# Layer 3's layer norm moved from the activations into the weights and behind the product, in a four-layer graph kernel

**Trace summary.** The page is one execution under the profiler, slowest core; times in us unless marked ns, Lnnn a source line. Parts: engine busy times, 40 slices in busy tenths (PEclk is TensorE's granted clock), DMA queues, the critical chain, the costliest instruction groups (busy, mean ns, idle before and its releaser), DMA issues. The chain is left out here.

```text
span 298.9 us, 8081 instructions; the slowest of 8 cores (283.2 to 298.9 us)
## 1 busy us (share of the span) xinstructions
PE 275.0 (92%) x2095; PEld 255.9 (86%) x2095; DVE 217.4 (73%) x1055; ACT 210.6 (70%) x798; POOL 92.0 (31%) x211
## 2 busy tenths in 40 slices
PE   5799999999999999999999968998999989969774
PEld 4599998999898999999999957898999988968653
DVE  2489999999898998898999853455555557661852
ACT  1579897998899999999988753654646544527631
POOL 4245434447464644353443210000000003022630
PEclk9689999999999999999999995999999999979968
DMA  5987001211100000000000000000000000000002
GB/s 131 220 220 180 3 1 37 50 27 43 27 4 0 3 4 0 4 0 4 0 3 1 2 1 1 2 0 6 19 2 22 0 14 10 0 3 3 0 18 60
DMA packets 18911, 8.45 MB, mean 28 GB/s; under 512 B 4373, under 2 KB 18856, under 8 KB 18856
## 3 DMA queue, kind: packets, MB, share of 16 engines
q1 hardware_dynamic: 17892, 7.35, 10.2%
q10 hardware_dynamic: 964, 0.46, 0.6%
HBM read 6.37 MB, written 1.05 MB: 25 GB/s over the span
## 5 line engine op out<-in xcount | busy, mean ns | idle before, releaser
L1114 PE MATMUL bank<-xa_s,w_t 128*128 128x128 f32 x384 | 68.9, 287 | 0.7 <-DVE pre_s L855 0.3
L1114 PEld LDWEIGHTS bank<-xa_s,w_t 128*128 128x128 f32 x384 | 57.7, 200 | 2.3 <-DVE pre_s L855 0.8
L491 POOL TENSOR_TENSOR zw_s<-z_s,w_s 128x128 f32<-128x128 f32 x64 | 29.2, 456 | 67.4 <-ACT z_s L588 67.2
L1114 PE MATMUL bank<-w_s,w_t 128*128 128x128 f32 x258 | 43.9, 293 | 0.0
L1114 PEld LDWEIGHTS bank<-w_s,w_t 128*128 128x128 f32 x258 | 33.8, 191 | 1.5 <-DVE w_s L869 0.2
L602 ACT ACTIVATE h_a<-x_res,rs_a 128x128 f32<-128x128 f32 x64 | 30.8, 482 | 5.2 <-DVE rs_a L822 5.2
L700 ACT ACTIVATE r<-bank 128x128 f32<-128x128 f32 x40 | 11.1, 278 | 31.2 <-PE bank L1114 31.2
L849 DVE SCALAR_TENSOR_TENSOR hn_s<-bank,bcol,r_s 128x128 f32<-128x128 f32 x64 | 22.3, 349 | 11.1 <-ACT r_s L579 6.5
L1114 PE MATMUL bank<-m_s,w_t 128*128 128x128 f32 x126 | 27.3, 299 | 0.1
L457 POOL TENSOR_TENSOR rs_a<-rs_a,mhalf 128x2 f32<-128x2 f32 x32 | 25.6, 799 | 2.5
L1157 PE MATMUL bank<-pick,h_a 128*128 128x128 f32 x128 | 25.2, 280 | 0.0
(11 more groups left out here) (193 smaller groups left out, 760.7 us busy)
## 6 DMA issues: line engine op xcount, KB each, us to landing
x_res<-in_x_dram SPq DMA_DIRECT2D x15, 256.0 KB, 6.8
adj_s<-in_adj_dram SPq DMA_DIRECT2D x4, 128.0 KB, 7.2
adjn_scr<-low_s SPq DMA_DIRECT2D x1, 512.0 KB, 4.1
out_dram<-o_s SPq DMA_DIRECT2D x4, 128.0 KB, 2.1
h_own<-h_rows SPq DMA_DIRECT2D x24, 16.0 KB, 1.8
x_res<-in_x_dram SPq DMA_DIRECT2D x2, 128.0 KB, 3.5
w<-in_L_gnn_W_dram SPq DMA_DIRECT2D x2, 128.0 KB, 2.2
w_nat<-in_L_gnn_W_ih_dram ACTq DMA_DIRECT2D x1, 192.0 KB, 4.9
```

Of the source, the lines that this page charges most:

```text
L491: g_.tensor_tensor(zw_s[:, :], z_s[:, :], w_s[:, t % 2, :], ALU.mult).then_inc(zo_done, 1)
L1114: return mm(out_, l, r, start=start, stop=True, skip_group_check=True)
```

**Starting point.**

| what | value |
|---|---|
| time, median of 3 runs (lowest to highest) | 300.64 us (299.71 to 300.79) |
| profiled execution, its own time | 300.87 us |
| span of its slowest core (core 3) | 298.9 us (the 8 cores: 283.2 to 298.9) |
| busy over the span of core 3 | PE 92%, DVE 73%, ACT 70%, GpSimd 31% |
| first product of layer 1's last states, start | 264.30 us |
| first residual sum of layer 2 (`x3`), start | 274.75 us |
| last output tile written by DVE, start | 295.40 us |

**Reference program.**

```python
h = jnp.maximum(_layernorm(x, axis=-1), 0.0); x = x + layer0_gru_over_64_steps(h, adj)
h = jnp.maximum(_layernorm(x, axis=-1), 0.0); x = x + layer1_chain_over_nodes(h, adj)
h = jnp.maximum(_layernorm(x, axis=-1), 0.0); x = x + L2(h, adj)
h = jnp.maximum(_layernorm(x, axis=-1), 0.0); x = x + L3(h, adj)

def L2(x, adj):
    aggregated = jnp.einsum('bnm,bmd->bnd', adj, x)
    h = jax.nn.relu(((1.0 + eps) * x + aggregated) @ W1 + b1)     # 128 -> 256
    return h @ W2 + b2                                            # 256 -> 128

def L3(x, adj):
    h = layer_norm(x, ln_gamma, ln_beta)                          # eps 1e-5
    agg = jnp.einsum('bij,bjh->bih', adj, h)
    return x + relu(agg @ W_rel + b_rel + h @ W_root)
```

**Modification.** The centring of the inner norm and gamma go into the weights: with C the matrix that subtracts the mean of the rows, `wrc` = C diag(gamma) [W_rel, W_root], made once on the chip. Beta and both biases become `bias_rows`, two rows, which a product with two-row tiles (`sum_rows`, the adjacency's row sums and ones) puts into the bank of the last product (`constants`). The outer norm gives h3 = relu(x - mean) without rstd; one scale with the rstd of both norms stands behind `rel_root` (`scale_y`), with the variance of h3 taken with an epsilon scaled by the outer variance. The fold runs in rounds 64 to 71 of layer 0's pipeline, its constants are set in round 12. The bias b2 is added by GpSimd ahead of `x3` in place of transposed products on PE; the residual x + h3 is made by GpSimd for pairs 0 and 1. The steps of all engines are reordered, and `keep_busy` before the aggregation goes from 8 to 2 products.

```diff
                              (wrr[:, 0, :], d["L3_gnn_W_rel"]), (wrr[:, 1, :], d["L3_gnn_W_root"]),
-                             (b2_col[:, :], d["L2_gnn_b2"].rearrange("(p a) -> p a", a=1)),
-                             (brel_bc[:, :], d["L3_gnn_b_rel"].partition_broadcast(P)),
+                             (b2_bc[:, :], d["L2_gnn_b2"].partition_broadcast(P)),
+                             (brel_row[:, :], d["L3_gnn_b_rel"].rearrange("(a p) -> a p", a=1)),
...
+            def fold_constants(t):
+                if t == FOLD_AT - 52:
+                    g_.memset(avg[:, :], -1.0 / P).then_inc(s_fold0, 1)
+                    g_.memset(beta_at[:, :], 0.0).then_inc(s_fold0, 1)
+                    g_.memset(second_row[:, 0:1], 0.0).then_inc(s_fold0, 1)
+                    g_.memset(second_row[:, 1:2], 1.0).then_inc(s_fold0, 1)
+                    g_.memset(dsum[:, 4, :], 1.0).then_inc(s_fold0, 1)
...
             def r3(i):
 
                 def step(p):
-                    mv, rs = two(mv3[:, i, :, :], p), two(rs3[:, i, :, :], p)
-                    pool.wait_ge(q_mv[i], 2 * p + 2)
-                    g_.tensor_tensor(rs[:, :, 0:1], mv[:, :, 1:2], epsc[:, 0:2].rearrange("p (a b) -> p a b", b=1),
-                                     ALU.add).then_inc(q_ve[i], 1)
+                    rs = two(rs3[:, i, :, :], p)
                     pool.wait_ge(q_ve[i], p + 1)
                     g_.tensor_tensor(rs[:, :, 1:2], rs[:, :, 0:1], mhalf[:, 0:2].rearrange("p (a b) -> p a b", b=1),
                                      ALU.pow).then_inc(q_rs[i], 1)
                 return step
 
+            def x2_b2(p):
+                pool.wait_ge(q_h2, 2 * p + 2)
+                g_.tensor_tensor(x_two(p), x_two(p), b2_bc[:, :].rearrange("p (a n) -> p a n", a=1).to_broadcast([P, 2, P]),
+                                 ALU.add).then_inc(q_x2b, 1)
+
+            def x3h(p):
+                pool.wait_ge(q_rs[1], p + 1)
+                pool.wait_ge(q_h3, 2 * p + 2)
+                g_.tensor_tensor(two(rh3_s, p), two(h3_s, p), two(rs3[:, 1, :, 1:2], p).to_broadcast([P, 2, P]),
+                                 ALU.mult).then_inc(q_rh3, 1)
+                pool.wait_ge(q_rh3, p + 1)
+                g_.tensor_tensor(x_two(p), x_two(p), two(rh3_s, p), ALU.add).then_inc(q_x3h, 1)
+
+            pool.wait_ge(s_wload3, 16 * NW3)
             rstd2, rstd3, rstd_h3 = r3(0), r3(1), r3(2)
-            in_order([(rstd2, 0), (rstd2, 1), (rstd2, 2), (rstd2, 3), (rstd3, 0), (rstd3, 1), (rstd_h3, 0), (rstd3, 2),
-                      (rstd3, 3), (rstd_h3, 1), (rstd_h3, 2), (rstd_h3, 3)])
+            in_order([(rstd2, 0), (rstd2, 1), (rstd2, 2), (x2_b2, 0), (rstd2, 3), (x2_b2, 1), (x2_b2, 2), (x2_b2, 3),
+                      (rstd3, 0), (rstd_h3, 0), (rstd3, 1), (x3h, 0), (rstd_h3, 1), (rstd3, 2), (x3h, 1), (rstd_h3, 2),
+                      (rstd3, 3), (rstd_h3, 3)])
...
+            def fold_weights(t):
+                if t == FOLD_AT:
+                    act.wait_ge(s_wload3, 16 * NW3)
+                    act.wait_ge(s_wt_sb, 10)
+                    a.activation(wrr_g[:, :, :].rearrange("p c n -> p (c n)"), wrr[:, :, :].rearrange("p c n -> p (c n)"), ACT.Copy,
+                                 scale=bcol[:, 14:15]).then_inc(s_gamma, 1)
+                i = t - FOLD_AT - 4
+                if 0 <= i < NP:
+                    act.wait_ge(s_rows_ps, i + 1)
+                    a.activation(two(sum_rows, i).rearrange("p g n -> p (g n)"), bPrep[0:2, 0:2 * P], ACT.Copy).then_inc(s_rows, 1)
...
-            def norm_relu(i, tile, done):
-
-                def step(p):
-                    act.wait_ge(q_nm[i], p + 1)
-                    for g in (2 * p, 2 * p + 1):
-                        a.activation(tile[:, g, :], x_of(g), ACT.Relu, bias=rs3[:, i, g, 2:3], scale=rs3[:, i, g, 1:2]).then_inc(done, 1)
-                return step
+            def norm2(p):
+                act.wait_ge(q_nm[0], p + 1)
+                for g in (2 * p, 2 * p + 1):
+                    a.activation(h2_s[:, g, :], x_of(g), ACT.Relu, bias=rs3[:, 0, g, 2:3], scale=rs3[:, 0, g, 1:2]).then_inc(q_h2, 1)
+
+            def centred3(p):
+                act.wait_ge(q_nm[1], p + 1)
+                for g in (2 * p, 2 * p + 1):
+                    a.activation(h3_s[:, g, :], x_of(g), ACT.Relu, bias=rs3[:, 1, g, 2:3]).then_inc(q_h3, 1)
 
             def copy_agg(p):
                 act.wait_ge(q_agp, 2 * p + 2)
@@ -752,21 +798,21 @@
                     a.activation(hid_s[:, p, c, :], (banks[1], banks[7])[p % 2][:, 2 * c * P:2 * (c + 1) * P], ACT.Relu,
                                  bias=bcol[:, 12 + c:13 + c]).then_inc(q_his, 1)
 
-            def turn_g(p):
-                act.wait_ge(q_n3p, p + 1)
-                a.activation(flat(two(g3_s, p)), banks[3][:, 0:2 * P], ACT.Identity,
-                             bias=bcol[:, 15:16], scale=bcol[:, 14:15]).then_inc(q_g3, 1)
-
-            def copy_y1(p):
+            def copy_g(p):
+                act.wait_ge(q_h3p, p + 1)
+                a.activation(flat(two(g3_s, p)), banks[3][:, 0:2 * P], ACT.Copy).then_inc(q_g3, 1)
+
+            def scale_y(p):
                 act.wait_ge(q_y1p, p + 1)
-                a.activation(two(y1_s, p), banks[4 + p % 2][:, :].rearrange("p (j c n) -> p j c n", j=2, c=2)[:, :, 0, :],
-                             ACT.Copy).then_inc(q_y1, 1)
-
-            norm2, norm3 = norm_relu(0, h2_s, q_h2), norm_relu(1, h3_s, q_h3)
+                act.wait_ge(q_rs[2], p + 1)
+                for j in range(2):
+                    a.activation(y_s[:, 2 * p + j, :, :].rearrange("p c n -> p (c n)"), banks[4 + p % 2][:, 2 * j * P:2 * (j + 1) * P], ACT.Copy,
+                                 scale=rs3[:, 2, 2 * p + j, 1:2]).then_inc(q_y1, 1)
+
             in_order([(norm2, 0), (norm2, 1), (copy_agg, 0), (norm2, 2), (copy_agg, 1), (norm2, 3), (hidden, 0),
-                      (hidden, 1), (copy_agg, 2), (hidden, 2), (copy_agg, 3), (norm3, 0), (hidden, 3), (norm3, 1),
-                      (turn_g, 0), (norm3, 2), (copy_y1, 0), (norm3, 3), (turn_g, 1), (copy_y1, 1), (turn_g, 2),
-                      (turn_g, 3), (copy_y1, 2), (copy_y1, 3)])
+                      (hidden, 1), (copy_agg, 2), (hidden, 2), (copy_agg, 3), (centred3, 0), (hidden, 3), (copy_g, 0),
+                      (centred3, 1), (scale_y, 0), (copy_g, 1), (centred3, 2), (scale_y, 1), (copy_g, 2),
+                      (centred3, 3), (scale_y, 2), (copy_g, 3), (scale_y, 3)])
...
+            def fold_weights(t):
+                if t == FOLD_AT:
+                    dve.wait_ge(s_fold0, 5)
+                    dve.wait_ge(s_wt_sb, 10)
+                    v.tensor_copy(beta_at[:, 0:4:3], bcol[:, 15:16].to_broadcast([P, 2])).then_inc(s_gamma, 1)
+                if t == FOLD_AT + 2:
+                    dve.wait_ge(s_fold_ps, 1)
+                    v.tensor_tensor(wrc[:, :, :].rearrange("p c n -> p (c n)"), wrr_g[:, :, :].rearrange("p c n -> p (c n)"),
+                                    bPrep[:, 0:2 * P], ALU.add).then_inc(s_fold, 1)
+                    v.tensor_copy(bias_rows[:, :], bPrep[0:2, 2 * P:3 * P]).then_inc(s_fold, 1)
...
-            def nm3(i):
+            def var_eps(i):
                 def step(p):
-                    mv, rs = two(mv3[:, i, :, :], p), two(rs3[:, i, :, :], p)
-                    dve.wait_ge(q_rs[i], p + 1)
-                    v.scalar_tensor_tensor(out=rs[:, :, 2:3], in0=mv[:, :, 0:1], scalar=-1.0, in1=rs[:, :, 1:2],
-                                           op0=ALU.mult, op1=ALU.mult).then_inc(q_nm[i], 1)
+                    dve.wait_ge(q_mv[i], 2 * p + 2)
+                    v.tensor_scalar(two(rs3[:, i, :, 0:1], p), two(mv3[:, i, :, 1:2], p), LN_EPS, None, ALU.add).then_inc(q_ve[i], 1)
                 return step
+
+            def mean_rstd2(p):
+                dve.wait_ge(q_rs[0], p + 1)
+                v.scalar_tensor_tensor(out=two(rs3[:, 0, :, 2:3], p), in0=two(mv3[:, 0, :, 0:1], p), scalar=-1.0,
+                                       in1=two(rs3[:, 0, :, 1:2], p), op0=ALU.mult, op1=ALU.mult).then_inc(q_nm[0], 1)
+
+            def minus_mean3(p):
+                dve.wait_ge(q_mv[1], 2 * p + 2)
+                v.tensor_scalar(two(rs3[:, 1, :, 2:3], p), two(mv3[:, 1, :, 0:1], p), -1.0, None, ALU.mult).then_inc(q_nm[1], 1)
+
+
+
+            def var_eps_h3(p):
+                dve.wait_ge(q_mv[2], 2 * p + 2)
+                dve.wait_ge(q_ve[1], p + 1)
+                v.scalar_tensor_tensor(out=two(rs3[:, 2, :, 0:1], p), in0=two(rs3[:, 1, :, 0:1], p), scalar=LN_EPS,
+                                       in1=two(mv3[:, 2, :, 1:2], p), op0=ALU.mult, op1=ALU.add).then_inc(q_ve[2], 1)
 
             def x3(p):
                 dve.wait_ge(q_w2p, p + 1)
-                dve.wait_ge(q_h2, 2 * p + 2)
+                dve.wait_ge(q_x2b, p + 1)
                 v.tensor_tensor(x_two(p), x_two(p), half((banks[2], banks[6])[p % 2])[:, 0:2, :], ALU.add).then_inc(q_x3, 1)
 
```

(129 more changed lines are left out.)

**Forecast.** Chains of latencies, more than full engines, were taken to bound the tail and layer 0's drain. From 300.6 us, -2.2 us in the tail and +2.0 us in the drain gave 300.4 us, range 297.4 to 303.0.

**Outcome.** Run time went up by 3.1%.

| what | before | after |
|---|---|---|
| time, median (lowest to highest) | 300.17 us (299.45 to 300.79, 4 runs) | 309.25 us (308.62 to 310.49, 4 runs) |
| ratio after to before, 95% interval | | 1.0308 (1.0263 to 1.0354): slower |
| span of the slowest core (3 in both) | 298.9 us | 306.9 us |
| busy over that span | PE 92%, DVE 73%, ACT 70%, POOL 31% | PE 91%, DVE 72%, ACT 69%, POOL 31% |

The busy shares hardly move and don't show where the time went. The start times of a few instructions cut the span into stages. The table has each stage in the profiled execution of each kernel, as the median of the eight cores (lowest to highest).

The account below looks back on a forecast made before the run.

Parts of the forecast that it names:

- the fold costs 2.0 us in the drain: Drain of layer 0: the fold's products stand before the product of m, ACT's copies before the sigmoid; +2.0 us in all.
- from first x3 to last tile 20.3 us against 21.1 before: Tail: walking the new lists at the trace's durations gives 20.3 us from first x3 to last output tile, 0.8 less.
- taking the rstd powers off the way gains: Tail, norm 3: the power (0.89 us with GpSimd's queue) leaves the way to h3 and n3.
- the b2 products leave PE, 0.4 us: Tail: b2 products, 0.22 us a pair, leave PE; two pairs lie ahead of the second x3, 0.4 us gained.
- fewer fillers give 1.0 us: Before the aggregation: six of eight idle products leave, up to 2.2 us, but aggregation waits for norm 2; 1.0 counted.
- a way to 302.8 us: Aggregation and MLP: PE goes quiet with two fillers, low clock, 302.8 us; slower by over 0.5% had chance 0.31.

**Why the prediction was wrong.**

The forecast was 300.4 us, from 297.4 to 303.0 us, with 2.2 us gained in the tail and 2.0 us lost in the drain of the recurrence. Measured were 309.25 us, 3.1% (2.6 to 3.5%) slower.

**The loss has two main causes, the fold of the weights and DVE's new list.** The fold (the products, copies and sums that make the centred weights and the bias rows on the chip) stands in the last rounds of layer 0's recurrence, where every step is on the way to the end. On all eight cores the eight rounds of the drain took 24.3 us in place of 19.6 us, and with the fold alone added to the old kernel the time rose by 1.7% (304.28 against 299.41 us), about 5.2 us. DVE's new list makes the norm of pair 2 wait for pair 0's last product, the one with the adjacency. With two norm steps alone moved ahead of two finishing steps, the last stage (first `x3` to last output tile) took 17.87 us in place of 22.36 us on the median core, and the changed kernel was at a ratio of 1.0225 to the kernel before in place of 1.0308. By the ratios this is 2.5 us of the time (299 x 0.0083), and 4.8 us where the fold was left out as well (1.0258 to 1.0097). Against the old kernel the stage had grown by 3.6 us on the median core, but by only 1.1 us on core 3, the slowest, whose end had run at the low clock there too; so the stages of the median core don't add up to the time. A smaller third cause is the removal of six filler products, about 1.2 us by itself in the old kernel. With the fold left out, DVE reordered and the fillers back, the kernel was level with the old one (ratio 0.9976, 0.9941 to 1.0011).

**Step "the fold costs 2.0 us in the drain": right place, wrong size, 4.7 us.** The sum had the products' own length, 1.1 + 4 x 0.44 = 2.9 us, and then counted 2.0 us for all, "as the list may hide part". The list hid nearly nothing: with the fold's weights padded to 128 by 128, so that only length is left in it, the round with the first four products took 3.70 us in place of 2.57 us, 1.1 us more as summed. And three terms were missing.
- Change of weight shape. The weight loads had idle gaps of 0.22 to 0.33 us at these changes. With the padded weights the drain took 23.41 us in place of 24.30 us, so these changes cost 0.9 us. The Trainium skill's page "TensorEngine Tiling (Array Packing)", under "Key Properties", says that a change of tiling mode drains TensorE. If going from 128-column to 2-column weights is such a change, which no run here shows by itself, the trace agrees in kind: the gaps stand at the change of shape and vanish with equal shapes.
- ACT's copy. From the second pair on a row-sum product writes the bank that ACT has to copy first, and ACT does so at the end of its own round. The weight load waited 0.29 us for it in a round (the copy ended at 171.63 us, the row-sum product began at 171.74 us), with and without padding. ACT's copies had been named as standing in the way, but had no term.
- DVE's two steps. The centring sum (0.42 us) and the copy of the bias rows (0.27 us) stood ahead of `hn_s` in one round, which began 0.85 us after its sigmoid in place of 0.38 us: about 0.5 us on the recurrence.

**Step "from first x3 to last tile 20.3 us against 21.1 before": wrong on both sides.** The 21.1 us came from core 3, whose end ran at the low clock; cores with the clock up took 17.93 to 17.95 us to the start of the last tile, or 18.4 us to its end. The new list took 22.4 us to the start and 22.8 us to the end. That DVE "waits for each pair's conv before the next pair's norm" had been written down, but the 20.3 us put too small a price on it. In fact DVE waits 4.05 us, PE is quiet for a stretch behind it (busy 0.00 of 2 us from 292 to 294 us), the granted clock falls to 0.50 at 300 us, and the last product with both weights takes 1.58 us where it had taken 1.03 us for the pair before. With DVE's list reordered the clock was 1.00 to the end.

**Step "taking the rstd powers off the way gains": the mechanism is in the runs, the gain is not.** ACT makes h3 directly behind the mean, with no GpSimd power between. Yet with DVE reordered the last stage is 17.87 us, against 17.93 to 17.95 us on the old kernel's cores with the clock up: less than 0.1 us. What it gives is an end without the low clock on every core, where half of the old kernel's cores took 19.6 us or more.

**Step "the b2 products leave PE, 0.4 us": not to be seen.** With eight fillers in the changed kernel the first `x3` came 10.5 us behind the start of the last states, in place of 9.7 to 10.45 us in the old kernel.

**Step "fewer fillers give 1.0 us": wrong sign.** The forecast had named a way to 302.8 us, that PE goes quiet ahead of the aggregation and runs it and the MLP (the two-layer product) at the low clock, and that is what the runs showed: in the changed kernel core 3's granted clock was 0.50 from 276.0 to 279.3 us, behind two fillers. Where it happened a 256-column MLP product took 1.06 us in place of 0.60 us, and the stage from the last states to the first `x3` up to 12.9 us in place of 10.5 us. With two fillers in the old kernel alone it was slower by 0.4% (0.0 to 0.8%). The Trainium skill's page "TensorE: Matmul & The Clock Gate", under "What's actually happening", says that "the default state is throttled, and activity releases the throttle". The traces agree: with eight fillers all cores of the changed kernel had the short stage, with two only five of eight. The measured time was 6.4 us above those 302.8 us, because nothing in the forecast had the drain or DVE's wait at its true price.

**What is not settled.** The stage with layer 1, which the change doesn't touch, was 81.5 us (median core) in the profile before and 82.0 to 84.0 us in those of the other kernels, with no pattern by what they changed; whether some 1 us of the loss lies there wasn't tried. Leaving the fold alone out of the changed kernel gave a ratio of 1.0258 (1.0178 to 1.0338), a smaller gain than its stage of 4.7 us. About 2 us of the difference stand at the end of the span. In the two kernels with the fold left out and two fillers TensorE's closing instruction came 1.9 to 2.8 us behind those of the other engines, on all cores, and in none of the other eight kernels, that with the fold left out and eight fillers among them. Why is open. So the step from two to eight fillers with the fold left out (1.0097 to 0.9976) can't be read as the price of the low clock alone.

**What to carry to other kernels.**

Price a setup step that is "done once" by where it stands: in a recurrence or its drain each inserted product, the idle gaps at its change of shape, the copy of its bank and each vector step ahead of the next gate can add to the end in full, as they did here. When an in-order list is rewritten for several tiles in flight, put the next tile's ready work ahead of a step that waits for the oldest tile's last product. Take the price of a stage from several cores, but ask of the slowest what it adds to the time, and look at the granted clock behind filler products before they are removed. When a step is left out to price it, look through the whole span for time that came with the edit.

**What the runs showed of the hardware.**

- A TensorE product with 2-column or 1-row weights between products with 128 by 128 weights had 0.22 to 0.33 us of idle time at the change; padding the weights took it away and the rounds got no longer (2.97 us against 3.07 us in the round of the second row-sum product).
- One wait of 4 us on DVE, which was itself no bottleneck, cost twice: by itself and by the low clock of the products behind it (1.58 us in place of 1.03 us).
- The granted clock differed between cores that ran the same kernel: with two fillers the stage ahead of `x3` ran from 9.7 to 12.6 us over the cores of the old kernel, with eight from 9.7 to 10.45 us, and the last stage of the old kernel from 17.93 to 20.65 us.
- In two kernels TensorE's closing instruction ended 1.9 to 2.8 us behind all other engines, which lengthened the span on every core; one of them lost this delay with six more filler products.
